# Update stage of a message-passing kernel: the vector-product contractions two at a time, one in each column half of TensorE

## The chip, the cores and the metric

One Trainium2 chip; the program runs on one of its cores. The metric is the device time of one execution in microseconds (us), lower is better. A "granted clock" of 1.00 is TensorE at 2.4 GHz and 0.50 is TensorE at 1.2 GHz.

## The reference, cut to what matters

Two graph layers over 6250 nodes and 106250 edges. Both layers compute a message on every edge and add it into its target node. The change touches only the last step of the second layer, the update of each node. There `xs` (64 scalars) and `xv` (32 vectors of 3) are the node's own features, and `a0`, `a1` are the summed messages, of the same shapes:

```python
u0 = einsum('nu,nv,uvw->nw', xs, a0, Wu_ss) * INV64 + einsum('nui,nvi,uvw->nw', xv, a1, Wu_vv) * (INV_SQRT3 * INV32)
u1 = einsum('nu,nvi,uvw->nwi', xs, a1, Wu_sv) * INV_SQRT2048 + einsum('nui,nv,uvw->nwi', xv, a0, Wu_vs) * INV_SQRT2048
u0 = u0 + xs @ Lu_s * INV8
u1 = u1 + einsum('nui,uw->nwi', xv, Lu_v) * INV_SQRT32
return node_features + concatenate([u0, u1.reshape(n, 96)], -1)
```

The second term of `u0`, with `Wu_vv` (32 x 32 x 64), is the one that the change moves: for each node and each component i, the 1024 products of an `xv` and an `a1` are contracted with a 1024 x 64 matrix.

## The kernel before, in words

An edge stage that walks over 831 tiles of 128 edges fills the first 2970 us or so of the span. The update stage, `update_stage`, follows it and runs to the end. It cuts the 6250 nodes into 50 blocks of 125 nodes (TB) and groups four blocks (NB) into a chunk, so that there are 12 whole chunks and one of two blocks. Each engine has its own program, an order written out by hand; engines meet only at semaphores.

A chunk is walked in 24 steps h (OPS), six for each block. In the text, step 15 means h = 15, and "a pair of steps" is an even h and the odd one behind it. At every step TensorE (PE) does three things in this order:

- `copy_rows`: a bf16 matmul that spreads 32 of the chunk's vectors over 128 partitions into the PSUM tile `rep`, 500 columns (one per node of the chunk). There is one `rep`, so the matmul for step h + 1 waits for the product of step h.
- `contract`: an f32 matmul of 128 partitions onto 64 columns, which adds one product tile (`prod`) times a slice of `Wu_vv` into the PSUM tile `total`. Twenty-four of them make one total for a chunk. Even and odd chunks use partitions 0 to 63 and 64 to 127 of `total` in turn.
- one fill from `FILLS`: at the first, third, fourth and sixth step of a block `scalar_matrix` (a pair of 64-row f32 matmuls, 512 columns each, into `ym`), at the second and fifth `vector_matrix` (the same shape with the weights `w_sv` or `w_vs`, into the M part of `ym`).

At steps 12, 15, 18 and 21 `turn_sums` transposes a quarter of the next chunk's sums, and at step 9 (TOTAL_AT) `turn_total` transposes the previous chunk's total. Both write into the M part of `ym` too, so both wait until VectorE has read it (the semaphore `terms`).

VectorE (DVE) does at each step first `product` (rep times a_v into `prod`, three buffers in turn), then its share of `vector_terms` (six pieces of a block, 1.2 us each; pieces 0 and 1 at the block's third step, 2 at the fourth, 3 and 4 at the sixth, 5 at the first of the next block), of `reduce` (at the fourth and fifth) and of `reduce_scalars` (at the second). At step 10 `close_scalars` adds the turned total to the scalar sums, and `close_all` writes the chunk's result. GpSimd (POOL) halves the terms: for each block `halve` three times (two of them with a second, quartering addition), then `halve_scalars`; once a chunk, ahead of the second block, it also joins the three tables of sums (`add_tables`). The first piece of terms of a block (piece 0, 1 or 2) waits until POOL has halved the same piece of the block before, and POOL's first halving of a block waits for piece 3. ScalarE (ACT) scales and drains the `scalar_matrix` tiles (16 activations for each pair), copies the turned sums and, in `total_rows`, copies the finished total out of PSUM.

`vector_matrix` at the fifth step of a block waits for piece 2 and, through the counter `closed`, for the last `close_scalars`.

## Time and profile before

| | |
|---|---|
| median of 3 runs | 3879.17 us (3873.65 to 3882.32) |
| the profiled execution | 3879.22 us, span 3877.4 us |
| edge stage | 0 to about 2970 us of the span |
| update stage | about 2970 us to the end |
| first and last halving of a block on POOL | 2997.65 and 3851.21 us (block 0 and block 49) |
| from 3400 to 3470 us, busy of 70 us | PE 62.23, DVE 61.32, ACT 58.46, POOL 59.62 us |
| mean granted clock over the span | 0.861 |

How to read it: the update stage repeats a pattern of about 70.3 us for each chunk, from the first halving of one block to the first halving of the block four later. No engine is busy for the whole of it. PE's busy time is modelled by the profiler, and a record can overlap the next one by up to 0.1 us, so the distance between two starts says more than the length of a record. An f32 matmul leaves two records, so "x2" on the line of `contract` is one contraction and "x4" on a fill is its two matmuls.

### The profile page before, as it was taken

Reading aid. Unit: us, or ns where it says so; the run is one execution under the profiler, and the core shown is the slowest. Engines: PE = TensorE matmul, PEld = TensorE weight load, DVE = VectorE, ACT = ScalarE, POOL = GpSimd, SP = SyncE. Lnnn points to the kernel's source line nnn. Section 1 sums busy time; section 2 is a strip of 40 time slices with the busy share of each in tenths; the row PEclk is TensorE's granted clock in tenths of the full one; section 3 lists DMA queues with packets and bytes.
Section 4 is the critical chain, followed back from the end, with each engine's and each line's share of the span. In section 5 each row is a group of like instructions: output and inputs, shape, how many; then the busy total and the mean of one; then the engine's idle time right before and its main releaser. Section 6 shows DMA issues by size and latency. Waiting matters only on the chain. (4 is left out here: it accounts for less than half of the span.)

```text
span 3877.4 us, 69972 instructions
## 1 busy us (share of the span) xinstructions
PE 3096.0 (80%) x16382; PEld 2018.3 (52%) x16382; DVE 2412.3 (62%) x5801; ACT 1759.5 (45%) x6486; POOL 2992.4 (77%) x2003
## 2 busy tenths in 40 slices
PE   7788787778877777877777777888775898988887
PEld 4466666666666666666655656666552222222222
DVE  4346555555555555555555555555543888888887
ACT  4223333333333323333333333333333888888886
POOL 1246888888888888888888888888875888888887
PEclk9989888888789878878888888877856999999998
DMA  8425655566556556565556565565575111111110
GB/s 228 131 66 118 116 110 111 108 113 115 111 111 114 111 111 114 105 115 113 106 112 111 113 115 113 109 113 108 110 117 84 26 36 26 42 36 42 26 31 15
DMA packets 418707, 369.60 MB, mean 95 GB/s; under 512 B 84920, under 2 KB 373345, under 8 KB 418064
## 3 DMA queue, kind: packets, MB, share of 16 engines
q0 software_dynamic: 159552, 136.26, 25.1%
q1 hardware_dynamic: 255216, 216.53, 21.8%
q10 hardware_dynamic: 3552, 12.34, 0.8%
q8 instruction: 159, 2.61, 0.3%
q14 instruction: 228, 1.87, 0.2%
HBM read 238.50 MB, written 126.42 MB: 94 GB/s over the span
## 5 line engine op out<-in xcount | busy, mean ns | idle before, releaser
L765 POOL DMA_INDIRECT sums<-msg_late,idx_now x831 | 1365.3, 1643 | 271.8 <-issue 219.9
L753 POOL DMA_INDIRECT gathered<-table,src_i x831 | 867.0, 1043 | 404.8 <-issue 289.1
L1125 PEld LDWEIGHTS acc<-hot,msg 128*96 128x96 f32 (+1 forms) x6680 | 832.1, 196 | 482.3 <-issue 469.3
L1125 PE MATMUL acc<-hot,msg 128*96 128x64 f32 (+1 forms) x6680 | 837.7, 277 | 209.3 <-issue 151.9
L1022 ACT ACTIVATE msg_late<-msg_ps 128x160 f32<-128x160 f32 x831 | 249.1, 300 | 1428.4 <-PE msg_ps L1151 1339.9
L819 DVE TENSOR_TENSOR msg<-w_ps,gathered 128x256 f32<-128x256 f32 x418 | 177.0, 424 | 1012.8 <-DMA gathered<-table,src_i 654.6
L1406 ACT ACTIVATE y_terms<-ym,sums_in 125x64 f32<-125x64 f32 x3200 | 680.3, 462 | 128.0 <-PE ym L1484 127.2
L1151 PE MATMUL msg_ps<-window,turned_sb 80*128 80x160 f32 x1662 | 484.6, 379 | 32.3 <-ACT turned_sb L1028 26.3
L1108 PE MATMUL w_ps<-fc,hid 128*128 128x448 f32 x836 | 488.5, 673 | 0.6 <-ACT hid L1006 0.6
L1144 PE MATMUL turned_ps<-same,hot_late 128*80 128x128 f32 x1662 | 373.8, 312 | 0.0
L1342 POOL TENSOR_TENSOR half<-terms 125x1024 f32<-125x1024 f32 x100 | 235.6, 2356 | 138.7 <-DVE terms L1547 131.5
L823 DVE TENSOR_TENSOR msg<-w_ps,gathered 128x288 f32<-128x288 f32 x836 | 339.4, 447 | 0.0
L1151 PEld LDWEIGHTS msg_ps<-window,turned_sb 80*128 80x128 f32 x1662 | 309.6, 230 | 53.0 <-ACT turned_sb L1028 46.2
L1472 PE MATMUL total<-prod,w_vv 128*64 128x500 f32 (+1 forms) x624 | 334.6, 620 | 0.0
L1144 PEld LDWEIGHTS turned_ps<-same,hot_late 128*80 128x80 f32 x1662 | 290.3, 180 | 2.2
L1578 DVE TENSOR_TENSOR prod<-rep,a_v 128x500 f32<-128x500 f32 (+1 forms) x312 | 203.6, 653 | 72.1 <-issue 55.3
L1028 ACT ACTIVATE turned_sb<-turned_ps 80x128 f32<-80x128 f32 x831 | 225.0, 271 | 27.8 <-PE turned_ps L1144 3.6
L1355 POOL TENSOR_TENSOR y_half<-y_terms 125x2048 f32<-125x2048 f32 x50 | 225.9, 4519 | 3.8
L1484 PE MATMUL ym<-w_ss,hs_t_in 64*125 64x512 f32 x800 | 225.4, 640 | 0.5 <-ACT y_terms L1406 0.5
L1013 ACT ACTIVATE sum_v<-acc 64x192 f32<-64x192 f32 x167 | 54.0, 323 | 343.9 <-PE acc L1125 342.1
L1547 DVE TENSOR_TENSOR terms<-ym,sums_in 125x1024 f32<-125x1024 f32 x150 | 179.4, 1218 | 48.4 <-POOL whole L1342 40.6
L1108 PEld LDWEIGHTS w_ps<-fc,hid 128*128 128x128 f32 x836 | 162.4, 231 | 42.4 <-issue 21.0
(191 smaller groups left out, 4319.3 us busy)
## 6 DMA issues: line engine op xcount, KB each, us to landing
src_rows<-in_src SPq DMA_DIRECT2D x167, 320.0 KB
window<-maps SPq DMA_DIRECT2D x831, 50.0 KB
maps<-maps SPq DMA_DIRECT2D x50, 390.6 KB
es<-in_edge_t SPq DMA_DIRECT2D x84, 192.0 KB
gathered<-table,src_i POOLq DMA_INDIRECT x831, 2.8
sums<-msg_late,idx_now POOLq DMA_INDIRECT x831
sums<-zeros ACTq DMA_DIRECT2D x24, 500.0 KB, 4.4
es<-in_edge_t SPq DMA_DIRECT2D x84, 128.0 KB
```

Of the source, the lines that this page charges most:

```text
L753: pool.indirect_dma_start(gathered[:, n % BT, :], None, d["table0"][:, :], bass.IndirectOffsetOnAxis(ap=e["src_i"][:, n:n + 1], axis=0)) \
L765: pool.indirect_dma_start(d["sums1"][t % TABLES][:, :], bass.IndirectOffsetOnAxis(ap=e["idx_now"][:, g % 3, k:k + 1], axis=0), msg_late[:, ...
L823: dve.tensor_tensor(msg[:, to + t, 2 * S:MSG].rearrange("p (i w c) -> p i w c", i=3, w=3), spread(w[0:TE, pair % 2, t, 2 * S:W5].rearrange ...
L1022: act.activation(msg_late[:, t % BT, :], msg_ps[0:TE, 0:C], ACT.Copy).then_inc(s["msg_out"], 1)
L1108: pe.matmul(w[0:TE, pair % 2, :, 0:W5], hid[:, TE * p:TE * p + TE], b["fc2"][:, :, :], start=True, stop=True).then_inc(s["w_mm"], 1)
L1125: mm = pe.matmul(acc[0:m, c, :, ds(off, WIN)], msg[:, n % MSGS, col:col + m], hot[:, g % 2, k, 1:5, :], start=False, stop=(k == G - 1), sk ...
L1144: pe.matmul(turned_ps[0:rows, 0:TE], hot_late[:, g % 2, k, :, :].rearrange("p n k -> p (n k)"), same[:, g % 2, k, :], start=True, stop=Tru ...
L1151: pe.matmul(msg_ps[0:TE, 0:C], turned[:, t % 2, :], window[:, t % BT, :], start=True, stop=True) \
L1342: pool.tensor_tensor(to[:, :, :], terms[:, i, :, 0, :], terms[:, i, :, 1, :], ALU.add) \
L1355: pool.tensor_tensor(y_half[:, :, :], y_terms[:, n % 2, :, 0:S // 2], y_terms[:, n % 2, :, S // 2:S], ALU.add).then_inc(q["y_halved"], 1)
L1406: last = act.activation(y_terms[:, n % 2, :, v], ym[0:TB, Y_AT[pair], k, S * j:S * j + S], ACT.Copy, scale=sums[:, c % 2, 0, b, v:v + 1])
L1472: pe.matmul(total[totals(c), 0:n], w_vv[:, h % 8, :], prod[:, g % 3, 0:n], start=(h == 0), stop=(h == OPS - 1)).then_inc(q["done"], 1)
```

## The change

`contract` is replaced by `contract_two`. At every odd step it issues two contractions, of step h - 3 and h - 2, one into partitions 0 to 63 of `total` (column half 0 of the array) and one into partitions 64 to 127 (column half 1); even steps have no contraction. The last pair of a chunk is issued at step 1 of the next chunk, and the first pair of a chunk at its step 3, when it waits for ACT's copy of the previous total (`total_t`), because the whole of `total` now belongs to one chunk. `total_rows` copies 128 partitions where it copied 64, and stands one step later in ACT's order. `turn_total` is now a matmul, 128 partitions of `total_t` against a 128 x 64 tile `stack` (two identities on top of each other), so that turning also adds the two halves; it was a transpose of 64 partitions. `stack` is made by one addition on DVE at the start of the stage. `prod` has six buffers where it had three.

```diff
@@ -1241,12 +1241,13 @@
 
 
     q = sems("upd_", "loaded0 loaded1 sums0 sums1 chain a_wide turned a_t m y drained rep prod done "
-                     "total_t total terms halved quartered reduced y_halved y_reduced summed out stored0 stored1")
+                     "stacked total_t total terms halved quartered reduced y_halved y_reduced summed out stored0 stored1")
     NB, OPS = 4, 24
     NC = NB * TB
     BLOCKS, CHUNKS = N // TB, -(-N // NC)
     PERIOD = OPS // NB
     YV, PAIRS, QUARTERED = 8, 4, 2
+    PRODS, BEHIND = 6, 2
 
 
     FILLS = (("y", 0), ("m", 0), ("y", 1), ("y", 2), ("m", 1), ("y", 3))
@@ -1259,7 +1260,8 @@
         a_v = sb_in(ctx, "a_v", [128, 2, 3, NC])
         sums = sb_in(ctx, "sums_in", [TB, 2, TABLES, NB, C])
         a_wide = sb_in(ctx, "a_wide", [TB, NB, 2 * S + 12 * V])
-        prod = sb_in(ctx, "prod", [128, 3, NC])
+        prod = sb_in(ctx, "prod", [128, PRODS, NC])
+        stack = sb_in(ctx, "stack", [128, S])
         terms = sb_in(ctx, "terms", [TB, 3, V, 2, V])
         half, whole = sb_in(ctx, "half", [TB, V, V]), sb_in(ctx, "whole", [TB, V, V])
         quarter = sb_in(ctx, "quarter", [TB, QUARTERED, V, V // 2])
@@ -1290,10 +1292,6 @@
         def all_loaded(engine, c):
             if c > 0:
                 engine.wait_ge(loaded[c % 2], CHUNK_LOADS * ((c - 1) // 2 + 1))
-
-        def totals(c):
-
-            return slice(S * (c % 2), S * (c % 2) + S)
 
         with nc.Block() as block:
             @block.sync
@@ -1392,7 +1390,7 @@
                     act.wait_ge(q["done"], OPS * (c + 1))
                     act.wait_ge(q["total"], c)
                     n = TB * blocks(c)
-                    act.activation(total_t[totals(c), 0:n], total[totals(c), 0:n], ACT.Copy).then_inc(q["total_t"], 1)
+                    act.activation(total_t[:, 0:n], total[:, 0:n], ACT.Copy).then_inc(q["total_t"], 1)
 
                 def scale(n, pair):
 
@@ -1418,7 +1416,7 @@
                             turned_sums(c + 1, TURNS[h])
                         if b < blocks(c) and FILLS[at][0] == "y":
                             scale(NB * c + b, FILLS[at][1])
-                        if h == 0 and c > 0:
+                        if h == BEHIND - 1 and c > 0:
                             total_rows(c - 1)
                         if h == WIDEN_AT and following:
                             widen(c + 1)
@@ -1443,11 +1441,12 @@
                 def turn_total(c, fills, turns):
 
                     pe.wait_ge(q["total_t"], c + 1)
+                    pe.wait_ge(q["stacked"], 1)
                     pe.wait_ge(q["terms"], 3 * fills)
                     pe.wait_ge(q["a_t"], turns)
-                    at = totals(c)
                     for b in range(blocks(c)):
-                        mm = pe.transpose(turned[0:TB, S * b:S * b + S], total_t[at, TB * b:TB * b + TB], ident[at, at])
+                        mm = pe.matmul(turned[0:TB, S * b:S * b + S], total_t[:, TB * b:TB * b + TB], stack[:, :],
+                                       start=True, stop=True)
                     mm.then_inc(q["total"], 1)
 
                 def copy_rows(g):
@@ -1463,14 +1462,16 @@
                     pe.matmul(rep[:, 0:n], sel_v[:, k, :], parts[:, c % 2, i, 0:n], start=True, stop=True) \
                         .then_inc(q["rep"], 1)
 
-                def contract(g):
+                def contract_two(g):
                     c, h = divmod(g, OPS)
                     n = TB * blocks(c)
-                    if h == 0 and c >= 2:
-                        pe.wait_ge(q["total_t"], c - 1)
-                    pe.wait_ge(q["prod"], g + 1)
-                    pe.matmul(total[totals(c), 0:n], w_vv[:, h % 8, :], prod[:, g % 3, 0:n], start=(h == 0),
-                              stop=(h == OPS - 1)).then_inc(q["done"], 1)
+                    if h == 0 and c > 0:
+                        pe.wait_ge(q["total_t"], c)
+                    pe.wait_ge(q["prod"], g + 2)
+                    for k in range(2):
+                        mm = pe.matmul(total[S * k:S * k + S, 0:n], w_vv[:, (h + k) % 8, :], prod[:, (g + k) % PRODS, 0:n],
+                                       start=(h == 0), stop=(h + 2 == OPS))
+                    mm.then_inc(q["done"], 2)
 
                 def scalar_matrix(n, pair):
 
@@ -1507,7 +1508,8 @@
                     for h in range(OPS):
                         b, at = divmod(h, PERIOD)
                         copy_rows(OPS * c + h + 1)
-                        contract(OPS * c + h)
+                        if h % 2 and OPS * c + h > BEHIND:
+                            contract_two(OPS * c + h - 1 - BEHIND)
                         if b < blocks(c):
                             kind, k = FILLS[at]
                             if kind == "y":
@@ -1521,6 +1523,7 @@
                         if c + 1 < CHUNKS and h in TURNS:
                             turn_sums(c + 1, TURNS[h], fills)
                             turns += 1
+                contract_two(OPS * CHUNKS - BEHIND)
                 turn_total(CHUNKS - 1, fills, turns)
 
             @block.vector
@@ -1573,9 +1576,9 @@
                     n = TB * blocks(c)
                     dve.wait_ge(q["a_t"], 4 * c + 2 + h // 8)
                     dve.wait_ge(q["rep"], g + 1)
-                    if g >= 3:
-                        dve.wait_ge(q["done"], g - 2)
-                    dve.tensor_tensor(prod[:, g % 3, 0:n], rep[:, 0:n], a_v[:, c % 2, h // 8, 0:n], ALU.mult) \
+                    if g >= PRODS:
+                        dve.wait_ge(q["done"], g - PRODS + 1)
+                    dve.tensor_tensor(prod[:, g % PRODS, 0:n], rep[:, 0:n], a_v[:, c % 2, h // 8, 0:n], ALU.mult) \
                         .then_inc(q["prod"], 1)
 
                 def close_scalars(c):
@@ -1600,6 +1603,7 @@
 
                 add_first_tables()
                 product(0)
+                dve.tensor_tensor(stack[:, :], ident[:, 0:S], ident[:, S:2 * S], ALU.add).then_inc(q["stacked"], 1)
                 for c in range(CHUNKS):
                     for h in range(OPS):
                         product(OPS * c + h + 1)
```

## Rows read from the trace of the kernel before

**Rows 1.** Windows: busy us (and records) of PE, weight load, DVE, ACT, POOL; clock; DMA
```profile
3400.00:3470.00 70.00, 62.23 (x190) 16.62 (x186) 61.32 (x68) 58.46 (x267) 59.62 (x26) 0.95 0.14 36
...
3425.00:3430.00 5.00, 0.68 (x5) 0.17 (x2) 2.98 (x4) 5.00 (x26) 4.79 (x3) 0.97 0.01 2
3430.00:3435.00 5.00, 5.00 (x11) 1.64 (x11) 3.79 (x7) 2.06 (x5) 3.09 (x1) 0.50 0.00 0
```

**Rows 2.** Timeline of PE, one step: start us, length us, instruction [idle before <-releaser]
```profile
3405.40 0.39 PE L1463 MATMUL rep<-parts_in,sel_v 96*128 96x500 bf16 x1
3405.72 1.05 PE L1472 MATMUL total<-prod,w_vv 128*64 128x500 f32 x2
3406.70 1.13 PE L1484 MATMUL ym<-w_ss,hs_t_in 64*125 64x512 f32 x4
3407.76 0.39 PE L1463 MATMUL rep<-parts_in,sel_v 96*128 96x500 bf16 x1
```

**Rows 3.** Timeline of POOL: the first halving of four blocks in a row
```profile
3418.45 2.35 POOL L1342 TENSOR_TENSOR half<-terms 125x1024 f32<-125x1024 f32 x1
...
3437.84 2.36 POOL L1342 TENSOR_TENSOR half<-terms 125x1024 f32<-125x1024 f32 x1 [4.76 <-DVE terms L1547]
...
3454.43 2.36 POOL L1342 TENSOR_TENSOR half<-terms 125x1024 f32<-125x1024 f32 x1 [1.91 <-DVE terms L1547]
...
3471.01 2.36 POOL L1342 TENSOR_TENSOR half<-terms 125x1024 f32<-125x1024 f32 x1 [1.90 <-DVE terms L1547]
```

**Rows 4.** Timeline of DVE, between the terms of one block and the next halving
```profile
3447.96 1.22 DVE L1547 TENSOR_TENSOR terms<-ym,sums_in 125x1024 f32<-125x1024 f32 x1
...
3450.19 0.68 DVE L1578 TENSOR_TENSOR prod<-rep,a_v 128x500 f32<-128x500 f32 x1 [0.42 <-issue]
...
3453.14 2.35 DVE L1547 TENSOR_TENSOR terms<-ym,h_node 125x1024 f32<-125x1024 f32 x2
...
3461.00 0.67 DVE L1578 TENSOR_TENSOR prod<-rep,a_v 128x500 f32<-128x500 f32 x1
```

**Rows 5.** Timeline of PE around two transposes of sums, steps 15 to 20
```profile
3449.24 0.65 PE L1439 MATMUL ym<-ident,a_wide 125*128 125x125 f32 x4 [0.94 <-DVE terms L1547]
...
3457.26 0.65 PE L1439 MATMUL ym<-ident,a_wide 125*128 125x125 f32 x4 [0.41 <-DVE terms L1547]
...
3460.09 0.39 PE L1463 MATMUL rep<-parts_in,sel_v 96*128 96x500 bf16 x1
```

**Rows 6.** Timeline of PE from the transposed total on, steps 9 to 11
```profile
3429.87 1.07 PE L1450 MATMUL ym<-ident,total_t 64*125 64x64 f32 x4 [4.32 <-issue]
...
3431.40 1.93 PE L1472 MATMUL total<-prod,w_vv 128*64 128x500 f32 x2
3433.25 2.07 PE L1498 MATMUL ym<-w_vs,a_s 64*125 64x512 f32 x4
3435.26 0.60 PE L1463 MATMUL rep<-parts_in,sel_v 96*128 96x500 bf16 x1
```

**Rows 7.** Timeline of DVE in the same stretch
```profile
3432.16 0.41 DVE L1585 TENSOR_TENSOR y_sum<-y_sum,ym 125x256 f32<-125x256 f32 x1
...
3435.95 0.68 DVE L1578 TENSOR_TENSOR prod<-rep,a_v 128x500 f32<-128x500 f32 x1 [0.79 <-issue]
```

**Rows 8.** Timeline of PE in chunk 0, at step 15
```profile
3026.77 1.02 PE L1439 MATMUL ym<-ident,a_wide 125*128 125x125 f32 x4 [2.64 <-DVE terms L1547]
```

**Rows 9.** Timeline of POOL, blocks 1 and 2, chunk 0
```profile
3015.41 2.36 POOL L1342 TENSOR_TENSOR half<-terms 125x1024 f32<-125x1024 f32 x1
...
3033.55 2.35 POOL L1342 TENSOR_TENSOR half<-terms 125x1024 f32<-125x1024 f32 x1 [3.52 <-DVE terms L1547]
```

**Rows 10.** Timeline: POOL's very first halving
```profile
2997.65 2.35 POOL L1342 TENSOR_TENSOR half<-terms 125x1024 f32<-125x1024 f32 x1 [32.62 <-DVE terms L1547]
```

**Rows 11.** Timeline of POOL around the turned total of another chunk
```profile
3628.89 2.37 POOL L1342 TENSOR_TENSOR half<-terms 125x1024 f32<-125x1024 f32 x1
...
3647.61 2.36 POOL L1342 TENSOR_TENSOR half<-terms 125x1024 f32<-125x1024 f32 x1 [4.05 <-DVE terms L1547]
```

## Prediction

> **What bounds the kernel now.** I read the windows first. Over one chunk's length PE is busy 62.2 us of 70, and DVE 61.3 and POOL 59.6 are hardly behind it [rows 1]. Then the timeline of PE: a step is rep 0.32 us, contraction 0.98, fill 1.06, from start to start, 2.36 us in all, with nothing between [rows 2]. So 24 steps take 56.6 us of PE, and it looks like the bound. The third view says otherwise. The timeline of POOL shows the first halving of a block coming after 19.39, 16.59 and 16.58 us [rows 3]; the reader is to see that these distances repeat to a few hundredths, and that each halving that waits does so for DVE's terms (4.76, 1.91 and 1.90 us of idle). Only the halving at 3418.45, behind the table additions, has no idle before it: there POOL itself is the bound, and its block was 17.75 us long by the same timeline.
>
> What DVE does meanwhile is in the next view [rows 4]. Piece 2 of the terms starts at 3447.96, as soon as POOL has halved the piece before it, and pieces 3 and 4 start at 3453.14. Of these 5.18 us DVE is busy all but 0.42. The 0.42 is the wait for a rep, which stands behind PE's transpose, which waits for piece 2 itself, so a faster contraction doesn't shorten it. The loop of the stage is POOL's three halvings, DVE's piece 2, two products and two or three reductions, then terms for POOL again. PE is in step with that loop and not in it: it waits 0.94 and 0.41 us for terms before the transposes [rows 5], and 4.32 us before the turned total [rows 6].
>
> **The change, part by part.**
>
> Contractions. Two in the two column halves: the trace has no such pair. The nearest row is a fill, two matmuls in two row halves, which takes 1.06 us for 512 columns against 0.98 for a single contraction of 500 [rows 2]. If column halves overlap as row halves do, a pair costs 1.0 us where two cost 1.96; if they don't overlap, 1.96. I take 1.0. Two steps of PE are then 2 x 0.32 + 1.0 + 2 x 1.06 = 3.76 us against 4.72, and 12 pairs take 11.5 us of work off PE in a chunk. In ordinary blocks it is worth nothing, since DVE and POOL set the time; the cover would be gone only if a block came below some 11.3 us (three pairs of steps), and it takes 16.6.
>
> The Trainium skill, page "TensorE: Matmul & The Clock Gate", Part 3, bears on the 1.0 from both sides: it says that a weight load overlaps running matmuls only when its row group differs, which column halves over all 128 rows never have, and it also gives three column tiles a measured 2.38x. By the second figure the pair would be an estimated 0.98 x 2 / (2.38 x 2/3), about 1.24 us, and the sum would hardly move; the first is the rival "no overlap" below. No row here shows a column pair.
>
> Start of the stage. Before POOL has work, PE does set the pace: in chunk 0 DVE waits for rep and the first halving comes at 2997.65 [rows 10]. Followed through with the new order, there is no contraction at steps 0 to 2 and one pair at 3 and at 5; the first halving depends on product, terms 0 to 2, second vector matrix, product, terms 3. I get it at about 2994.85: once **-2.8 us**. Bounds: 0 and -4 (steps 0 to 5 without any contraction would give 5.9, but the fills then wait for ACT).
>
> Turned total (12 times inside the stage). Four transposes start 0.25 us apart, 1.0 us in all, at a granted clock of 0.50 [rows 1, 6]. The f32 matmul has two records for each matmul as every f32 matmul in rows 2 has, so eight passes. Bounded by the weight loads: the last transposes lie 0.21 us apart at this clock, so 4 x 0.21 = +0.84 us (bounds 0 and +1.0). Rep behind it comes at 3431.70, DVE's product and `close_scalars` at 3433.0 instead of 3432.16 [rows 7]. The vector matrix waits for that, not for the contraction, which no longer stands at this step: it starts at about 3433.43 against 3433.25 [rows 6], rep at 3435.44 against 3435.26, the product at 3436.1 against 3435.95 [rows 7]. So +0.2 each, **+2.4 us** together (bounds: -0.6 each if the turn costs no more, since the matrix could start when `close_scalars` allows, +0.5 at the upper end).
>
> Contraction waiting for `total_t` at step 3: ACT copies the old total at the same place as before, after the first scaling, and the pair is issued within 0.1 us of it. Behind it stand a fill, which has 1 us to spare, and rep, whose next product is DVE's and later. Nothing. Six `prod` buffers: DVE never waits for `done` on the old three; nothing. `stack`, one small addition on DVE behind product 0: it lies in the 0.5 us for which DVE waits for rep; nothing. 128 partitions in `total_rows`: ACT's time goes with columns, nothing. The tail: two turned blocks, two more passes each at half clock: **+0.4 us**.
>
> The clock. This is where less work can hurt. In chunk 0, PE stood idle 2.64 us before a transpose, the clock fell and the four transposes took 1.02 us [rows 8] where they take 0.65 [rows 5]; that block came out at 18.14 us [rows 9] instead of 16.59 [rows 3], so the fall cost 1.56. After idles of 0.94 and 0.41 [rows 5] the clock stayed. With the change PE reaches those waits earlier. Followed through steps 16 to 18, its fill ends at 3455.0 and the transpose still starts at 3457.26, when the terms are there: idle 2.26 us instead of 0.41. Before the transposes at steps 15 and 21 it is about 1.8 instead of 0.94. 2.26 lies near the 2.64 that fell. I expect a fall at step 18 in about half of 12 chunks. Its price: 1.56 less the 0.43 us by which rep would be ready early (3460.1 + 0.48 is 3460.57 for a product that DVE starts at 3461.00 [rows 4, 5]), so 1.1, and 6 x 1.1 = **+6.6 us** (bounds 0 and 24 x 1.56 = 37).
>
> In chunk 0 the fall exists already, and behind it stands one matmul less: vector matrix and rep come 1.0 us earlier: **-1.0**, once.
>
> After the turned total the clock is 0.50 for some 5 us [rows 1]. How long it lasts already moves that block, 19.39 us here [rows 3] and 18.72 in another chunk [rows 11]. With the change PE is idle again for 1.2 us behind the turn, while it waits for `close_scalars`; before, the contraction of 1.85 us filled that [rows 6]. So I expect the clock to rise later in some chunks, and put half of the 0.7 on each: 12 x 0.35 = **+4.2** (bounds 0 and 18, if steps 11 and 12 stay slow everywhere).
>
> Sum: -2.8 + 2.4 + 0.4 + 6.6 - 1.0 + 4.2 = +9.8 us. Against the profiled execution (3879.22, span 3877.4, so 1.8 around it), which is the median of 3879.17 to 0.05, this gives 3889 us, 0.25% slower.
>
> **The rivals.**
>
> Nothing happens: the clock doesn't fall more often and rises as before. Then -2.8 + 2.4 + 0.4 - 1.0 = -1.0: 3878 us. For it: no idle of 2.26 is in these rows, and 2.64 is one case. Against it: the gap nearly reaches that case.
>
> Faster: the turned total is cheap. If eight passes take the 1.0 us of four, or the clock is back by step 10, the matrix starts at 3432.65 and its successors come 0.6 us earlier each chunk: 12 x -0.6 = -7.2, with -2.8 - 1.0 + 0 = -11: 3868 us. It decides from an extra cost of the turn below some 0.2 us. For it: that block alone, of the four, has PE in its loop (DVE idle 0.79 us before the product [rows 7]). Against it: two passes for each f32 matmul everywhere else.
>
> The pair doesn't overlap. Odd steps are then 0.32 + 1.96 + 1.06 = 3.34 us, and rep after the transpose at steps 12 and 18 comes 0.55 us too late for DVE. 24 x 0.55 = 13, the turn and one slow step behind it 12 x 1.2 = 14, less 2 at the start: about +26, 3905 us. For it: one 128-row operand stream is all that a single matmul is seen to have. Against: row halves do overlap, and keep two streams.
>
> Clock falls nearly everywhere (three or four times a chunk): from +20 to +40 us, 3900 to 3920.
>
> **How the numbers follow.** More falls, as forecast: 0.40. Nothing happens: 0.30. Faster: 0.12. No overlap: 0.08. Falls everywhere: 0.10. A measurement here can tell about 0.2%, 7.8 us, from no change. The forecast's own range, 3880 to 3898, lies about three quarters beyond +7.8. Slower: 0.30 + 0.08 + 0.10, with little else, 0.48; faster: 0.12 and a little of "nothing", 0.14; same: 0.38. The range takes in the faster case and the lack of overlap: 3867 to 3908.
>
> **What the new profile would show.** The pair as x4 records from one start to the next rep or fill of about 1.0 us (1.96 if there is no overlap). PE busy well below 62 of 70 us, with blocks on POOL still at 17.75 and 16.6 us: right that PE was not in the loop; blocks at 15 to 16 would make the whole argument wrong. The first halving near 2994.9. Eight records for the turned total, 1.7 us or so. Idle of about 2.3 us before the transpose at step 18, and blocks behind it of 17.7 us where the clock fell. Wrong would also be a total wait at step 3 that delays the fill, or ACT found late with its scaling.

## The result and the profile after

The change made the kernel slower by about half a per cent. Over 15 runs of each, the changed kernel took 3895.81 us in the median (3882.0 to 3915.16), the kernel before 3877.19 us (3862.39 to 3889.31); the ratio is 1.0056 with a 95% interval of 1.0043 to 1.0068, that is +17 to +26 us. The two medians lie 18.6 us apart, inside that interval. The forecast was 3889 us, +0.25%, in a range of 3867 to 3908. The profiled execution of the changed kernel took 3895.99 us, its span is 3894.2 us.

The windows of the changed kernel (columns as in [rows 1]):

```profile
3400.00:3470.00 70.00, 53.05 (x189) 15.24 (x186) 60.11 (x66) 56.69 (x262) 57.79 (x27) 0.90 0.14 36
3429.00:3434.00 5.00, 1.54 (x8) 1.57 (x9) 1.82 (x2) 5.00 (x24) 4.92 (x2) 0.82 0.00 2
3434.00:3439.00 5.00, 3.75 (x10) 1.14 (x11) 3.87 (x7) 0.98 (x3) 1.53 (x1) 0.50 0.00 0
```

PE is relieved as intended: 53.1 us busy of 70 instead of 62.2 [rows 1]. DVE and POOL do the same work and are busy for less of the time, which is what a longer chunk looks like. The clock is 0.90 instead of 0.95 on average over the stretch.

PE's timeline after, first two adjacent steps with a pair, then the turned total (these answer [rows 2, 6]):

```profile
3420.89 0.39 PE L1462 MATMUL rep<-parts_in,sel_v 96*128 96x500 bf16 x1
3421.20 1.06 PE L1472 MATMUL total<-prod,w_vv 128*64 128x500 f32 x4
3422.19 1.13 PE L1499 MATMUL ym<-w_sv,hs_t_in 64*125 64x512 f32 x4
...
3432.46 1.91 PE L1448 MATMUL ym<-stack,total_t 128*125 128x64 f32 x8 [4.67 <-DVE terms L1550]
3434.17 0.62 PE L1462 MATMUL rep<-parts_in,sel_v 96*128 96x500 bf16 x1
3436.04 2.07 PE L1499 MATMUL ym<-w_vs,a_s 64*125 64x512 f32 x4 [1.25 <-DVE y_sum L1588]
3438.04 0.60 PE L1462 MATMUL rep<-parts_in,sel_v 96*128 96x500 bf16 x1
```

Two contractions take 0.99 us from start to start, as long as one took. The turned total has its eight records and takes 1.71 us instead of 0.99, and behind it PE waits another 1.25 us for `close_scalars`, where the contraction used to run.

POOL's timeline after (this answers [rows 3]): the first halvings of three blocks early in the stage, and of four blocks later on.

```profile
3081.16 2.36 POOL L1340 TENSOR_TENSOR half<-terms 125x1024 f32<-125x1024 f32 x1 [5.08 <-DVE terms L1550]
...
3098.48 2.35 POOL L1340 TENSOR_TENSOR half<-terms 125x1024 f32<-125x1024 f32 x1 [2.63 <-DVE terms L1550]
...
3115.76 2.36 POOL L1340 TENSOR_TENSOR half<-terms 125x1024 f32<-125x1024 f32 x1 [2.60 <-DVE terms L1550]
```

```profile
3420.90 2.36 POOL L1340 TENSOR_TENSOR half<-terms 125x1024 f32<-125x1024 f32 x1
...
3440.62 2.33 POOL L1340 TENSOR_TENSOR half<-terms 125x1024 f32<-125x1024 f32 x1 [5.09 <-DVE terms L1550]
...
3458.39 2.34 POOL L1340 TENSOR_TENSOR half<-terms 125x1024 f32<-125x1024 f32 x1 [3.13 <-DVE terms L1550]
...
3474.90 2.35 POOL L1340 TENSOR_TENSOR half<-terms 125x1024 f32<-125x1024 f32 x1 [1.88 <-DVE terms L1550]
```

Blocks that took 16.59 us take 17.32 and 17.28 in the early chunk, 17.77 and 16.51 in the later one; the block with the turned total takes 19.72. From the first block's halving to the last one's the changed kernel needs 876.6 us (2990.88 to 3867.43) where the kernel before needed 853.6 (2997.65 to 3851.21 in the table of the profile before): 23.0 us more. The edge stage happened to end 5.8 us earlier in this execution (first transpose of the update stage at 2972.80 instead of 2978.64), which is why the spans differ by 16.8 only. Counted from the first transpose, the update stage alone is 22.6 us longer. The table below gives the mean length of each block of a chunk, taken between the first halvings on POOL over chunks 1 to 10 of the profiled execution, and holds all runs of this study. The ratio of each experiment, and the us quoted with it, are against executions of the kernel before that ran beside it (medians of 3872.7 to 3874.9 us), so the medians of different rows are not to be subtracted:

| kernel | median us | ratio to before (95%) | 1st to 2nd halving (turned total) | 2nd to 3rd | 3rd to 4th | 4th to next 1st (tables) |
|---|---|---|---|---|---|---|
| before | 3877.2 | 1 | 19.15 | 16.61 | 16.62 | 17.62 |
| changed | 3895.8 | 1.0056 (1.0043 to 1.0068) | 19.64 | 17.55 | 17.07 | 17.61 |
| before_short | 3891.5 | 1.0050 (1.0032 to 1.0068) | 18.83 | 16.83 | 18.46 | 17.62 |
| before_turn_mm | 3888.7 | 1.0037 (1.0021 to 1.0053) | 19.98 | 16.63 | 16.62 | 17.63 |
| lag_single | 3884.4 | 1.0029 (1.0013 to 1.0045) | 18.33 | 18.56 | 16.83 | 17.61 |
| fill_both | 3872.3 | 0.9997 (0.9980 to 1.0015) | 18.57 | 17.13 | 16.57 | 17.60 |
| fill_sums | 3887.6 | 1.0032 (1.0019 to 1.0046) | 19.73 | 17.68 | 16.57 | 17.60 |
| fill_all | 3864.0 | 0.9973 (0.9959 to 0.9987) | 18.80 | 16.55 | 16.57 | 17.61 |
| before_fill_total | 3862.5 | 0.9968 (0.9952 to 0.9983) | 17.87 | 16.59 | 16.62 | 17.62 |
| before_fill_two | 3863.3 | 0.9965 (0.9949 to 0.9981) | 17.86 | 16.59 | 16.62 | 17.61 |
| before_mm_fill | 3865.8 | 0.9981 (0.9965 to 0.9998) | 18.32 | 16.59 | 16.62 | 17.62 |
| before_early | 3852.8 | 0.9938 (0.9915 to 0.9961) | 17.30 | 16.59 | 16.62 | 17.63 |
| fill_early | 3856.2 | 0.9961 (0.9943 to 0.9979) | 17.52 | 16.53 | 16.56 | 17.60 |

The lesson of the last column is that POOL's own work, with the table additions, sets that block in every kernel, whatever PE does. What the changed kernel loses in a chunk is 0.49 + 0.94 + 0.45 = 1.88 us.

How one of these blocks gets longer shows in PE's timeline behind the transpose of step 15 of the early chunk, and in two windows around it:

```profile
3092.72 0.65 PE L1437 MATMUL ym<-ident,a_wide 125*128 125x125 f32 x4 [1.54 <-DVE terms L1550]
3093.20 0.38 PE L1462 MATMUL rep<-parts_in,sel_v 96*128 96x500 bf16 x1
3094.08 1.89 PE L1499 MATMUL ym<-w_vs,a_s 64*125 64x512 f32 x4 [0.51 <-issue]
3095.90 0.60 PE L1462 MATMUL rep<-parts_in,sel_v 96*128 96x500 bf16 x1
```

```profile
3088.00:3093.00 5.00, 3.27 (x16) 0.88 (x13) 5.00 (x7) 4.48 (x22) 4.79 (x3) 1.00 0.03 10
3094.00:3097.50 3.50, 3.42 (x9) 0.74 (x9) 2.97 (x5) 3.31 (x16) 1.85 (x1) 0.55 0.02 5
```

PE idles 1.54 us, gets the transpose and a rep out, idles another 0.51, and then the clock is down: the vector matrix takes 1.82 us from start to start instead of 1.06, the next rep starts that much late, and DVE, which waited for no rep at this place before [rows 4], waits 0.53 us for it and starts its terms late:

```profile
3096.59 0.68 DVE L1581 TENSOR_TENSOR prod<-rep,a_v 128x500 f32<-128x500 f32 x1 [0.53 <-issue]
3097.19 2.34 DVE L1550 TENSOR_TENSOR terms<-ym,h_node 125x1024 f32<-125x1024 f32 x2
```

That is one of two ways in which the second block gets longer, and the chunks show one or the other. In chunks 0 to 4 the clock falls at step 15. In chunks 5 to 9 it doesn't, and the block is longer still (17.7 to 17.9 us): there the slow stretch behind the turned total lasts some 10 us, where it is some 7 in the kernel before, and reaches the fill of step 11, behind which the next rep stands. In the later chunk above, PE, the window and DVE's product, and last the same product in the kernel before:

```profile
3440.43 2.07 PE L1485 MATMUL ym<-w_ss,hs_t_in 64*125 64x512 f32 x4
```

```profile
3439.00:3444.00 5.00, 4.88 (x13) 0.89 (x9) 3.75 (x5) 1.44 (x8) 3.30 (x2) 0.65 0.68 174
```

```profile
3442.92 0.68 DVE L1581 TENSOR_TENSOR prod<-rep,a_v 128x500 f32<-128x500 f32 x1 [1.25 <-issue]
```

```profile
3438.81 0.67 DVE L1578 TENSOR_TENSOR prod<-rep,a_v 128x500 f32<-128x500 f32 x1
```

DVE waits 1.25 us for the rep where it waited for none.

### The profile page after: what moved, and what is told of

Read it like the earlier page. It is cut to its first block and busy times, and to the rows that moved or that the text cites. A ratio compares the mean times of both kernels' runs of the same rounds, so it can differ in the third digit from the quotient of the medians.

```text
span 3894.2 us, 69921 instructions
## 1 busy us (share of the span) xinstructions
PE 3008.4 (77%) x16266; PEld 2027.4 (52%) x16432; DVE 2414.7 (62%) x5802; ACT 1754.0 (45%) x6486; POOL 2979.9 (77%) x2003
## 5 line engine op out<-in xcount | busy, mean ns | idle before, releaser
L753 POOL DMA_INDIRECT gathered<-table,src_i x831 | 856.4, 1031 | 410.1 <-issue 287.0
L1485 PE MATMUL ym<-w_ss,hs_t_in 64*125 64x512 f32 x800 | 237.3, 672 | 1.3 <-ACT y_terms L1404 1.2
L1472 PE MATMUL total<-prod,w_vv 128*64 128x500 f32 (+1 forms) x624 | 185.7, 679 | 10.1 <-ACT total_t L1393 10.1
```

What stands on the lines that cost most here:

```text
L753: pool.indirect_dma_start(gathered[:, n % BT, :], None, d["table0"][:, :], bass.IndirectOffsetOnAxis(ap=e["src_i"][:, n:n + 1], axis=0)) \
L1485: mm = pe.matmul(ym[0:TB, Y_AT[pair], k, :], hs_t[S * k:S * k + S, c % 2, nodes], w_ss[S * k:S * k + S, YV * pair:YV * pair + YV, :].rearr ...
```

## The experiments

Two theories other than that of the clock were put beside it: that the eight passes of the turned total are the whole loss ("turned total"), and that the new order is (the lag, the wait for `total_t`, the wider copy: "order"). "us" behind a ratio is that ratio's difference from 1, times the time of the kernel before.

**before_short: the kernel before, PE merely relieved.** Contractions over half of the nodes from the second on; the sums of the other half of the nodes are left out.

```diff
-                    pe.matmul(total[totals(c), 0:n], w_vv[:, h % 8, :], prod[:, g % 3, 0:n], start=(h == 0),
+                    m = n if h == 0 else n // 2
+                    pe.matmul(total[totals(c), 0:m], w_vv[:, h % 8, :], prod[:, g % 3, 0:m], start=(h == 0),
```

> The kernel before, with the contractions of steps 1 to 23 over half of the nodes of the chunk only (250 of 500 columns; the sums of the others are left out). PE has about 0.45 us less work at every step, nothing else is changed: no pair, no lag, the transposed total. Theory 'clock' (PE that works less stands idle longer before the transposes, its clock falls there, and the block behind gets longer): blocks of 17.3 us instead of 16.6 in at least half of the chunks, falls of the clock behind idles of 1.5 us and more at steps 15, 18 or 21, time +5 to +15 us over before. Theory 'turned total' (only the eight passes of the turned total cost): no change, within 3 us. Theory 'order' (lag, wait for total_t, wider copy): no change. A view in which PE is the bound: faster by 20 us or more.

Measured: ratio 1.0050, +19 us, with less work and nothing else changed. Its timelines of PE and POOL and its windows, at the transpose of step 21:

```profile
3464.03 1.09 PE L1439 MATMUL ym<-ident,a_wide 125*128 125x125 f32 x4 [2.08 <-DVE terms L1548]
3464.91 0.63 PE L1463 MATMUL rep<-parts_in,sel_v 96*128 96x500 bf16 x1
3465.47 1.10 PE L1473 MATMUL total<-prod,w_vv 128*64 128x250 f32 x2
3466.49 2.07 PE L1499 MATMUL ym<-w_vs,a_s 64*125 64x512 f32 x4
3468.50 0.60 PE L1463 MATMUL rep<-parts_in,sel_v 96*128 96x500 bf16 x1
```

```profile
3464.40:3470.00 5.60, 5.60 (x14) 1.64 (x12) 3.37 (x6) 3.93 (x17) 2.89 (x1) 0.50 0.00 1
```

```profile
3452.64 2.35 POOL L1342 TENSOR_TENSOR half<-terms 125x1024 f32<-125x1024 f32 x1 [2.02 <-DVE terms L1548]
...
3471.08 2.38 POOL L1342 TENSOR_TENSOR half<-terms 125x1024 f32<-125x1024 f32 x1 [3.79 <-DVE terms L1548]
```

An idle of 2.08 us, the clock at 0.50 behind it, and a block of 18.44 us. It comes at this place in each of the ten chunks, and costs 1.84 us where some 0.7 was expected, so +19 us lies above the expected +5 to +15: the direction was forecast, the size was not. Neither rival theory has anything to say about this kernel, and PE as the bound is excluded.

**before_turn_mm: the f32 matmul for the turned total, alone.**

```diff
-                        mm = pe.transpose(turned[0:TB, S * b:S * b + S], total_t[at, TB * b:TB * b + TB], ident[at, at])
+                        mm = pe.matmul(turned[0:TB, S * b:S * b + S], total_t[at, TB * b:TB * b + TB], ident[at, at],
+                                       start=True, stop=True)
```

> The kernel before, with one part of the change alone: the total is turned by an f32 matmul (64 partitions against the identity, eight passes) instead of four transposes. Theory 'turned total': the chunk's block with the turned total grows from 19.1 to 19.4 us by 0.5 or more, 12 of them +6 us and more, all of the loss if nothing else costs, so up to +20. Theory 'clock': the turn costs 0.7 us more on PE at half clock, of which the contraction behind it hides nothing (it stands behind close_scalars' way), so +0.5 to +0.8 for each of 12, +6 to +9 us; the other blocks stay at 16.6.

Measured: 1.0037, +14 us; the block of the turned total takes 19.98 instead of 19.15, the others are as before. 12 x 0.83 = 10 us in the profiled execution, above the 6 to 9 expected; the runs say more still, 8 to 21 us. So this part is dear by itself. In the changed kernel the block grew by 0.49 only. There the vector matrix starts 3.58 us behind the start of the turn (3432.46 to 3436.04), here 4.23 (3430.66 to 3434.89), because here the contraction of step 10 stands between. Both theories keep a share.

**lag_single: the new order without the pair.** Two contractions at each odd step as in the changed kernel, both into one column half, and the total transposed.

```diff
-                        mm = pe.matmul(total[S * k:S * k + S, 0:n], w_vv[:, (h + k) % 8, :], prod[:, (g + k) % PRODS, 0:n],
-                                       start=(h == 0), stop=(h + 2 == OPS))
+                        mm = pe.matmul(total[totals(c), 0:n], w_vv[:, (h + k) % 8, :], prod[:, (g + k) % PRODS, 0:n],
+                                       start=(h + k == 0), stop=(h + k + 1 == OPS))
```

> The changed kernel with the pairing undone: the same places in the order (two contractions at each odd step, two to three steps late, six product buffers), but both into one column half, one after the other, and the total transposed from 64 partitions. PE's work is that of the kernel before. Theory 'clock': PE is busy again in the odd steps, no falls other than at the turned total; rep behind the transposes of steps 12 and 18 may come up to 0.55 us late, so between -3 and +13 us against before, blocks 16.6 to 17.1. Theory 'order': the loss of the change stays, +15 to +22 us. Theory 'turned total': equal to before within 3 us.

Measured: 1.0029, +11 us, inside what the theory of the clock allowed and below what that of the order asked. But the blocks are not those that I expected: 18.33 and 18.56 where 19.1 and 16.6 to 17.1 were due. The first is shorter, since no contraction stands behind the turned total, the second longer; together they are 1.1 us over the kernel before, 13 us in 12 chunks. Contractions bunched at odd steps cost something even when PE is as busy as before. PE's and DVE's timelines behind the turned total show what:

```profile
3427.89 3.55 PE L1475 MATMUL total<-prod,w_vv 128*64 128x500 f32 x4
3431.36 1.13 PE L1488 MATMUL ym<-w_ss,hs_t_in 64*125 64x512 f32 x4
```

```profile
3432.90 0.68 DVE L1584 TENSOR_TENSOR prod<-rep,a_v 128x500 f32<-128x500 f32 x1 [1.91 <-issue]
```

The two contractions run at the fallen clock, take 3.47 us in a row, and DVE waits 1.91 us for the rep behind them. In chunk 0, which turns no total, the same order gives blocks of 16.52 and 16.83 us. So bunching is nearly free at full clock (0.2 us in the third block) and dear behind a fall. How much of this is in the changed kernel, whose bunches are half as long, the runs with added matmuls show below.

**fill_both: the changed kernel, with idle time of PE filled.** bf16 matmuls into `rep`, overwritten before anyone reads them. They wait until DVE has read the old `rep`, and stand where PE waits for DVE's terms anyway.

```diff
+                def busy_rep(g, times):
+
+                    c, n = g // OPS, TB * blocks(g // OPS)
+                    pe.wait_ge(q["prod"], g + 1)
+                    for _ in range(times):
+                        pe.matmul(rep[:, 0:n], sel_v[:, 0, :], parts[:, c % 2, 0, 0:n], start=True, stop=True)
...
                         if c > 0 and h == TOTAL_AT:
+                            busy_rep(OPS * c + h + 1, 12)
                             turn_total(c - 1, fills, turns)
...
+                        if c > 0 and c + 1 < CHUNKS and h in TURNS:
+                            busy_rep(OPS * c + h + 1, {12: 2, 15: 4, 18: 3, 21: 4}[h])
                         if c + 1 < CHUNKS and h in TURNS:
                             turn_sums(c + 1, TURNS[h], fills)
```

> The changed kernel with work put into PE's idle time and nothing taken away: bf16 matmuls of 500 columns into rep, whose results are overwritten, 2 to 4 of them before the transposes of steps 12, 15, 18 and 21 and 12 of them before the turned total, where PE would wait for terms anyway. Theory 'clock': falls at steps 15 and 21 are gone and blocks are 16.6 again; the turned total runs at full clock or recovers sooner, so that its block is 18.3 to 19.0 instead of 19.7; against before -15 to +3 us, 15 to 30 us faster than the changed kernel. Theories 'turned total' and 'order': no faster than the changed kernel (+19 us against before), or slower by the added work.

Measured: 0.9997, no different from before, so some 23 us faster than the changed kernel by work that is thrown away. Both rival theories forecast no gain here and fall as whole explanations. The first block and the third came out as expected (18.57 and 16.57), the second did not: it is 17.6 us in every other chunk, where a slow stretch is left behind the turned total.

**fill_sums: only the part before the transposes of sums.**

> The changed kernel with added bf16 matmuls into rep (2, 4, 3 and 4 of them, overwritten) only before the transposes of steps 12, 15, 18 and 21; the turned total is left as changed. Theory 'clock': the falls at steps 15 and 21 are gone and with them their 0.73 us each (6.9 us in the profiled ten chunks), the turned total and the slow block behind it stay; so 7 to 10 us faster than the changed kernel, +9 to +13 us against before. Theory 'turned total' alone: no gain over the changed kernel.

Measured: 1.0032, +13 us, as expected in sum. The timeline of PE at the transpose of step 15 shows the idle filled:

```profile
3441.00 1.02 PE L1457 MATMUL rep<-parts_in,sel_v 96*128 96x500 bf16 x4 [0.42 <-DVE prod L1590]
3442.13 0.65 PE L1437 MATMUL ym<-ident,a_wide 125*128 125x125 f32 x4
```

But only the third block came back (17.07 to 16.57); the second stayed at 17.68. In this profile the slow stretch behind the turned total lasts some 10 us in each of the ten chunks, so the second block is everywhere like that of the changed kernel in chunks 5 to 9. Over ten chunks the four blocks come to 3 us less than in the changed kernel and not the 6.9 expected; that the runs agree with the forecast is partly luck.

**fill_all: filler at steps 10 and 4 as well.**

```diff
+                        if c > 0 and h == 4:
+                            busy_rep(OPS * c + h, 4)
                         copy_rows(OPS * c + h + 1)
...
+                                if c > 0 and h == TOTAL_AT + 1:
+                                    busy_rep(OPS * c + h + 1, 4)
                                 vector_matrix(NB * c + b, k, turns, closed)
```

> The changed kernel with the added matmuls of the run with both kinds (before the transposes and before the turned total) and four more at two places: at step 10, between rep and the vector matrix that waits for close_scalars, and at step 4 before rep. In the run with both kinds a fall was left behind the turned total, after an idle of 1.25 us, and cost every second chunk 1.0 us. Theory 'clock': that fall goes, blocks are 18.4, 16.6, 16.6 and 17.7 us in every chunk, 5 to 8 us faster than the run with both kinds: -6 to -10 us against before. If instead the added matmuls are in the way of the real ones, it is the same as that run or slower.

Measured: 0.9973, -10 us. The second block is 16.55 in every chunk. The first is 18.35 in six of ten, and 19.2 to 19.8 in four; in these four the clock still falls in the turned total's block (in one of them it is 0.76 on average from 3420 to 3425 us), which was expected to be gone. The second and third block are now 0.05 us shorter than in the kernel before, with the late pairs, the wait for `total_t` and the wider copy all in place. So in these blocks the theory of the order explains nothing, nor does bunching cost anything here, once the clock is held.

**before_fill_total and before_fill_two: the same medicine for the kernel before.** Twelve matmuls before the turned total, and in the second run four more at step 10.

> The kernel before with twelve added bf16 matmuls into rep (overwritten) before the turned total, where PE idles 4.3 us. Theory 'clock': the clock stays at 1.00 through the turn, its block takes 18.2 to 18.5 us instead of 19.1 to 19.4, 12 of them: -8 to -13 us against before. If the 19.1 us come from DVE's own work there (close_scalars, close_all), no change.

> As the run before it, with four more added matmuls at step 10 between the contraction and the vector matrix that waits for close_scalars. In the kernel before the contraction already stands there, so the wait is short and the four may push the vector matrix back by up to 0.8 us. Theory 'clock': no fall is left to take away, so equal to the run with twelve, or slower by up to 12 x 0.5 = 6 us.

Measured: 0.9968 and 0.9965, -12 and -14 us. The first one's timelines of PE and POOL, and a window over the turned total:

```profile
3416.02 2.70 PE L1458 MATMUL rep<-parts_in,sel_v 96*128 96x500 bf16 x12 [1.01 <-DVE prod L1586]
3419.34 0.62 PE L1450 MATMUL ym<-ident,total_t 64*125 64x64 f32 x4 [0.61 <-issue]
3419.89 0.39 PE L1470 MATMUL rep<-parts_in,sel_v 96*128 96x500 bf16 x1
```

```profile
3407.89 2.38 POOL L1342 TENSOR_TENSOR half<-terms 125x1024 f32<-125x1024 f32 x1
...
3425.78 2.36 POOL L1342 TENSOR_TENSOR half<-terms 125x1024 f32<-125x1024 f32 x1 [3.21 <-DVE terms L1555]
```

```profile
3415.00:3420.00 5.00, 3.38 (x19) 1.70 (x17) 2.78 (x4) 5.00 (x25) 4.79 (x3) 1.00 0.01 2
```

The four transposes take 0.55 us instead of 0.99, the clock is 1.00, and the block is 17.89 us, shorter than the 18.2 to 18.5 expected. So the kernel before lost 12 to 15 us to a fallen clock in its own right (the runs say 12, the blocks 12 x 1.28). Filler at step 10 adds nothing there.

**before_mm_fill: the f32 turn at full clock.** The edits of before_turn_mm and before_fill_total together.

> The kernel before with the total turned by the f32 matmul of eight passes, and the twelve added matmuls before it that keep PE busy. With the matmul alone the block grew from 19.15 to 19.98 us (means of ten chunks), with the added matmuls alone it shrank to 17.87. Theory 'the eight passes cost what they take at the granted clock': at full clock the extra four take about 0.4 us where they took 0.8 at half, so the block is 18.3 us, 12 x 0.4 = 5 us slower than with the added matmuls alone, -5 to -9 us against before. If half of the 0.83 came from a clock that stayed low for longer, the same. If the passes cost 0.8 at either clock: block 18.7, about -3 us.

Measured: 0.9981, -7 us, block 18.32: the four extra passes cost 0.45 us at clock 1.00 against 0.83 at the fallen clock.

**before_early and fill_early: real work as filler.** In before_early eight filler matmuls, then the contraction and the rep of step 10, all before the turned total; in fill_early the edits of fill_all and the rep of step 10 moved likewise.

```diff
                         if c > 0 and h == TOTAL_AT:
+                            busy_rep(OPS * c + h + 1, 8)
+                            contract(OPS * c + h + 1)
+                            copy_rows(OPS * c + h + 2)
                             turn_total(c - 1, fills, turns)
...
-                        copy_rows(OPS * c + h + 1)
-                        contract(OPS * c + h)
+                        if c == 0 or h != TOTAL_AT + 1:
+                            copy_rows(OPS * c + h + 1)
+                            contract(OPS * c + h)
```

> The kernel before with eight added matmuls (overwritten) before the turned total, and behind them, still before the turned total, the contraction and the rep of step 10, moved there from behind it. The added work shrinks to what real work doesn't fill. DVE's product of step 10 then no longer waits 0.54 us for a rep behind the turn: block 17.3 us instead of 17.87, 12 x 0.5 = 6 us faster than twelve added matmuls alone, -16 to -20 us against before. If the moved matmuls end after the terms, they push the turn back and it is the same or slower than -12.

> The changed kernel with all the added matmuls of the run 'fill_all' and the rep of step 11 issued before the turned total. As in the kernel before, product 11 no longer waits for it: block 17.8 to 18.0 us instead of 18.35, 12 x 0.5 = 6 us faster than that run, -13 to -18 us against before. It stays slower than the kernel before with the same treatment, because the turn takes eight passes: if pairing were worth something in itself once the clock is held up, it would be the faster one.

Measured: 0.9938 (-24 us) and 0.9961 (-15 us); both beat the kernel before. PE's and POOL's timelines and the window of before_early:

```profile
3413.04 1.05 PE L1479 MATMUL total<-prod,w_vv 128*64 128x500 f32 x2
3414.03 0.38 PE L1470 MATMUL rep<-parts_in,sel_v 96*128 96x500 bf16 x1
3414.56 0.62 PE L1450 MATMUL ym<-ident,total_t 64*125 64x64 f32 x4 [0.15 <-issue]
3416.11 1.13 PE L1505 MATMUL ym<-w_vs,a_s 64*125 64x512 f32 x4 [0.93 <-DVE y_sum L1596]
```

```profile
3403.13 2.36 POOL L1342 TENSOR_TENSOR half<-terms 125x1024 f32<-125x1024 f32 x1
...
3420.43 2.35 POOL L1342 TENSOR_TENSOR half<-terms 125x1024 f32<-125x1024 f32 x1 [2.63 <-DVE terms L1558]
```

```profile
3380.00:3450.00 70.00, 63.04 (x203) 17.41 (x203) 62.86 (x71) 60.43 (x272) 61.45 (x27) 1.00 0.14 36
```

The block is 17.30 us and the clock 1.00 over the whole chunk. The -24 us lie beyond the expected -16 to -20, though its interval (-33 to -15) takes them in; fill_early is inside its range. The changed kernel with similar care is no faster than the kernel before with it (17.52 against 17.30 in that block, 0.06 us the other way in each of the next two): once the clock is held, pairing is worth nothing in the profile, as a PE that is not in the loop should show. The two are not alike in every added matmul, and the intervals of their ratios overlap, so which of them is faster stays open.

## Why the prediction was right, and where it was off

The mechanism was right. PE is not in the loop of the stage; relieving it gave nothing in any block, and before_short shows it without the rest of the change. The forecast of slower, for reasons of the clock, held; the middle, +10 us, was half of the measured +22 (0.56% of 3877). The measured median of 3895.8 still lies in that case's own range of 3880 to 3898; by the ratio, taken from the 3879.17 us of the prediction, it is 3901, just beyond it and in the rival of falls nearly everywhere (+20 to +40 us). The truth lies between the two cases: the clock fell more often than forecast, 33 times in the first twelve chunks against 12 in the kernel before by the granted clock of the two traces, but one at step 15, 18 or 21 cost 0.7 us where 1.1 to 1.56 was put down. That the whole range was hit owes something to these two errors working against each other. The chances hold a small slip too: of 3880 to 3898 some 60% lies beyond +7.8 us, not three quarters.

The overlap of the pair was taken as 1.0 us from the fills; measured 0.99. The Trainium skill, "TensorE: Matmul & The Clock Gate", Part 3, ties the overlap of weight loads to different row groups and gives 2.38x for three column tiles; the first would have meant no overlap, and the trace sides with the second: two column halves over the same 128 rows take 0.99 us where one contraction takes 0.98.

The start: forecast -2.8 us. From the first transpose to the first halving the changed kernel took 18.08 us in its profiled execution against 19.01, with its first fill still at half clock (2.07 us long at 2978.19); in fill_sums, fill_both and fill_all, which change nothing there and run that fill in 1.13, the same stretch takes 16.2, 2.8 less. In the kernel before and its variants this stretch was 19.0 to 19.7 us or, in two of them, 21.1, so the size of this term is partly chance.

The turned total: eight passes take +0.72 us where +0.84 was forecast, the vector matrix starts 0.20 us later behind the turn's start (3.58 against 3.38) where 0.2 was forecast, and the block grew by 0.49 where 0.2 + 0.35 was forecast. The tail grew by 0.5 (from block 49's halving to the end, 26.23 to 26.75) where 0.4 was forecast.

The term that failed in size is that of the clock: "a fall at step 18 in about half of 12 chunks", 6.6 us. Step 18 has idles of 0.90 to 1.94, not 2.26, and a fall in three chunks, the last ones. Most falls came at steps 15 and 21, in chunks 0 to 4 and behind idles of 1.54 to 1.68 (3.0 at step 15 of chunk 0), for which I had 1.8 and no fall in the sum. And where there was none at step 15, the slow stretch behind the turned total reached into the second block; the 4.2 us for "the clock to rise later in some chunks" were meant for the first block alone. Together they made the second and third block 0.94 and 0.45 us longer, 1.39 x 12 = 17 us, where the sum has 6.6 for them. I had read the 0.94 that stayed and the 2.64 that fell as bounds and put the edge near 2.3. The profile of the changed kernel shows that the length of an idle alone doesn't decide: three times in a row, behind waits of 1.54 to 1.74 us, the transposes took 0.65 us and the vector matrix after the first of them 1.13, their times at the full clock,

```profile
3453.24 0.65 PE L1437 MATMUL ym<-ident,a_wide 125*128 125x125 f32 x4 [1.54 <-DVE terms L1550]
...
3454.61 1.13 PE L1499 MATMUL ym<-w_vs,a_s 64*125 64x512 f32 x4 [0.51 <-issue]
...
3461.21 0.65 PE L1437 MATMUL ym<-ident,a_wide 125*128 125x125 f32 x4 [1.74 <-DVE terms L1550]
...
3469.75 0.65 PE L1437 MATMUL ym<-ident,a_wide 125*128 125x125 f32 x4 [1.64 <-DVE terms L1550]
```

where at 3092.72, behind the same 1.54, the vector matrix took 1.89. Chunk 0 gave back 0.4 us (18.14 to 17.78) and not 1.0, and lost 0.7 in the next block by a new fall.

The wait for `total_t` at step 3, costed at nothing with 0.1 us of stall, stalls PE 0.84 us on average (10.1 us in 12 times by the wait sums). It was still free, since POOL sets that block. The wider copy was put at nothing because ACT's time goes with columns; it takes 838 ns instead of 583, and was free for the same reason. The profiled update stages differ by 22.6 us and the ratio says 21.7; how much of that agreement is chance stays open, as the changed kernel's runs spread over 33 us. Open too is what decides whether the clock falls behind an idle of 1.5 us.

## What to carry to other kernels

Ask of an engine that looks busiest what the loop waits for, and if it is another engine, don't expect anything from relieving it. On TensorE look for a loss: here the work that it no longer did became idle time, and at the clock of 0.50 that followed the vector matrix that others wait for took 1.8 to 2.0 us instead of 1.06. Before a long wait of TensorE, put real work that is ready (here the next contraction and rep), or, failing that, matmuls whose result is thrown away: thrown-away work alone gave the kernel before 12 to 14 us of 3873, with real work moved up it gave 24. The changed kernel with them is faster than the kernel before without them, but not faster than the kernel before with them. And a join that rides on a transpose is not free: the f32 matmul in its place left eight records where the transposes left four, and took 1.71 us for 0.99.

## What the runs showed that I had not expected

Less work on one engine, all else equal, cost 19 us (before_short), about as much as the whole change.

ACT's copy of the total, 500 columns, takes 838 ns from 128 partitions in all kernels with pairs and 583 ns from 64 in the others, while its copies of the turned sums into `a_v`, also 128 partitions of 500 columns, take 587 ns in the median, and none of those copies, those into `a_s` included, more than 720. So it isn't the number of partitions alone; what it is was not tried.

The vector matrix of step 16 starts 0.88 us behind its rep in the changed kernel and waits 0.51 us for nothing that the profile names; the program has it wait there for ACT's copy of the turned sums. In the kernel before, the contraction stood in that place.
